# The order of loads at the head of each super of a scan: values and Gram rows against the decay rows

**Trace summary.** The page is one execution under the profiler, slowest core; times in us unless marked ns, Lnnn a source line. Parts: engine busy times, 40 slices in busy tenths (PEclk is TensorE's granted clock), DMA queues, the critical chain, the costliest instruction groups (busy, mean ns, idle before and its releaser), DMA issues. The chain is left out here.

```text
span 1287.8 us, 15776 instructions; the slowest of 8 cores (1257.7 to 1287.8 us)
## 1 busy us (share of the span) xinstructions
PE 990.7 (77%) x4311; PEld 613.3 (48%) x4311; DVE 896.0 (70%) x2347; ACT 603.4 (47%) x1547; POOL 607.4 (47%) x708
## 2 busy tenths in 40 slices
PE   1776766699999954887788786678768856858998
PEld 1332322268888841544454454345435534416484
DVE  5999989768888863677577676567957856883210
ACT  7999989455666623444344344333413422402110
POOL 0000000045455516666667774698689679752000
PEclk9777787799999987788787889676966967858999
DMA  2512212024684654444342336424542535108300
GB/s 82 180 66 79 80 62 73 31 94 149 195 218 155 176 144 129 132 132 132 107 123 91 107 108 204 164 87 159 178 125 108 205 92 171 74 1 334 143 1 17
DMA packets 117320, 157.92 MB, mean 123 GB/s; under 512 B 5760, under 2 KB 96992, under 8 KB 111856
## 3 DMA queue, kind: packets, MB, share of 16 engines
q1 hardware_dynamic: 115216, 138.55, 34.0%
q10 hardware_dynamic: 2016, 18.35, 4.3%
HBM read 129.97 MB, written 26.92 MB: 122 GB/s over the span
## 5 line engine op out<-in xcount | busy, mean ns | idle before, releaser
L1243 ACT ACTIVATE sc_X<-sc_pX,sc_mask 64x16 f32<-64x16 f32 (+4 forms) x768 | 138.5, 274 | 137.5 <-PE sc_pC L1139 134.1
L1175 PE MATMUL sc_pW<-sc_busy 128*128 128x512 bf16 x498 | 167.9, 468 | 23.8 <-DVE sc_KN L1423 23.8
L529 POOL TENSOR_TENSOR pr_wl<-ab_w,pr_wh 128x512 fp32r<-128x512 f32 x80 | 103.4, 1304 | 96.2 <-ACT pr_wh L601 96.2
L1313 DVE TENSOR_TENSOR sc_pC<-sc_zt,sc_pC 128x128 f32<-128x128 f32 (+5 forms) x126 | 51.6, 409 | 138.4 <-PE sc_pC L1139 111.5
L306 ACT ACTIVATE f_lev<-f_m,f_half_of,f_less 128x1024 uint16<-128x1024 int32 (+2 forms) x102 | 137.4, 1455 | 13.5 <-PE f_po L266 6.9
L257 PE MATMUL f_pgu<-f_xnT,f_lev 128*128 128x512 f32 (+1 forms) x176 | 105.9, 769 | 44.5 <-DVE f_lev L363 44.5
L706 DVE SCALAR_TENSOR_TENSOR pr_y<-pr_pp,pr_cw,pr_y 128x511 f32<-128x511 f32 (+1 forms) x144 | 95.0, 660 | 30.9 <-ACT pr_y L628 27.4
L576 PE MATMUL pr_pp<-pr_xh,pr_wl 128*128 128x512 f32 (+2 forms) x320 | 114.2, 357 | 0.0
L513 POOL MEMSET pr_half<- 128x4 f32 x1 | 0.1, 102 | 235.4 <-POOLq L119 235.4
L576 PE MATMUL pr_pp<-pr_xh,pr_wh 128*128 128x512 f32 (+2 forms) x320 | 111.1, 347 | 0.0
L576 PE MATMUL pr_pp<-pr_xl,pr_wh 128*128 128x512 f32 (+2 forms) x320 | 111.0, 347 | 0.0
(11 more groups left out here) (196 smaller groups left out, 2465.0 us busy)
## 6 DMA issues: line engine op xcount, KB each, us to landing
sc_Gr<-gk_d SPq DMA_DIRECT2D x64, 448.0 KB, 8.2
ab_w<-in_W ACTq DMA_DIRECT2D x14, 1280.0 KB, 6.2
sc_Gq<-gq_d SPq DMA_DIRECT2D x8, 2048.0 KB, 7.7
sc_Ab<-al_d SPq DMA_DIRECT2D x14, 1024.0 KB, 5.7
sc_b<-b_d SPq DMA_DIRECT2D x16, 512.0 KB, 5.2
f_idx<-in_idx SPq DMA_DIRECT2D x15, 512.0 KB, 4.3
ou_gu<-gu_d SPq DMA_DIRECT2D x1, 5504.0 KB, 33.2
gu_d<-f_lev SPq DMA_DIRECT2D x10, 512.0 KB, 2.9
```

Source lines behind the costliest of these rows:

```text
L529: pool.tensor_tensor(wl[h % 2][:, i, :, :], w[h % 2][:, i, :, :], wh[h % 2][:, i, :, :].bitcast(F32), ALU.subtract)\
L1175: pe.matmul(pW[:, :], busy[:, 0:P], busy[:, :], start=True, stop=True)
L1243: ins = act.activation(dst[..., n, :], src[..., n, :], ACT.Copy, scale=mask_[:, n:n + 1])
```

**Starting point.**

- time, median of 3 (lowest to highest): 1291.16 us (1289.72 to 1291.31)
- profiled execution: its time, and the span of its slowest core: 1289.52 us, 1287.8 us
- spans of the 8 cores: 1257.7 to 1287.8 us
- PE busy over the span: 990.7 us (77%)
- DVE busy: 896.0 us (70%)
- ACT busy: 603.4 us (47%)
- POOL busy: 607.4 us (47%)
- scan, 500 to 1160 us: PE, DVE, ACT, POOL busy: 496.91, 458.01, 239.42, 482.94 us of 660
- Gr loads (4 to a super): KB each, issue to landing: 448.0 KB, 8.2 us
- Ab load: 1024.0 KB, 5.7 us

**Computes.**

```python
def step(S, inp):                      # S: [heads, 128, 128]
    q_t, k_t, v_t, a_t, b_t = inp
    sk = einsum('ndq,nq->nd', S, k_t)
    err = sk - v_t
    S = S * a_t[:, :, None] - (b_t[:, None] * err)[:, :, None] * k_t[:, None, :]
    o_t = einsum('ndq,nq->nd', S, q_t)
    return (S, o_t)
x = x + 0.5 * ffn(layernorm(x))
x = x + attn(layernorm(x))             # projections, conv, silu, scan, norm, gate, Wo
x = x + 0.5 * ffn(layernorm(x))
```

**Modification.** In SP's loop over supers, the load of the next super's values comes right behind that of its keys, ahead of the wait for the turned decay row. The Gram rows are issued right behind the store of the decay row; the wait for that store and the broadcast load of `Ab` follow them. The load of the query Grams keeps its place at the end. Nothing is changed on the other engines.

```diff
                 if c < LAST:
                     load(c + 1)
+                    load_values(c + 1)
                 if c < LAST - 1:
 
                     sp.wait_ge(t_out, al_no(c) + 1)
                     sp.dma_start(al_d[c], aT[:, :]).then_inc(al_st, 16)
+                if c < LAST:
+                    load_grams(c + 1)
+                if c < LAST - 1:
+
                     sp.wait_ge(al_st, 16 * (c + 1))
                     for g in range(GR):
                         after(sp, s_dec[g], c)
                     sp.dma_start(Ab[:, :, :], al_d[c:c + 1].broadcast_to([P, N, D])).then_inc(al_ld, 16)
-                if c < LAST:
-                    load_grams(c + 1)
-                    load_values(c + 1)
-                    if is_q(c + 1):
-                        load_queries(c + 1)
+                if c < LAST and is_q(c + 1):
+                    load_queries(c + 1)
```

**Estimate beforehand.** The loop from decay row through the next super's loads to KN was taken to bound the scan. Fourteen supers at 2.3 us give about 32 us, the last loses 1 or 2: 1260 us, 8 in 10 between 1242 and 1280.

**After the run.** Faster: a run takes 3.1% less time than it did.

The change makes the kernel 3.1% faster: 1251.12 us (median of 4, 1246.74 to 1264.16) against 1291.24 us (1289.72 to 1292.36), a ratio of 0.9694 with a 95% interval of 0.9624 to 0.9765. All ratios, the averages of mean spans and the times of the two kernels with more filler matmuls leave disturbed (slow) executions out; the other medians do not.

What follows compares the result with a forecast made beforehand.

Steps and rivals of the forecast that it cites:

- At most about 45 us can be won, by who waits for GpSimd: Scan: VectorE's wait for KN without the first super, about 19 us, plus TensorE's 25 us for scaled keys, bound the gain.
- GpSimd waits 89.6 us for the values: Scan, GpSimd ahead of KN: it waits 89.6 us for the values, but what reaches other engines is less.
- KN 4 to 6 us earlier, about 3 us of it counting: Each super: KN ready 4 to 6 us earlier, about 3 us counting before VectorE, TensorE and ScalarE's own chain sets the pace.
- GpSimd is nearly full in supers with queries: Supers with queries: GpSimd has about 40 us of work in some 45, so only 2 to 3 us are won there.
- The Gram rows stay in the loop and gain by going ahead of the broadcast: SP's loads: Gram rows stay tied to the same event but go out 1.4 us earlier, without the 1 MB broadcast ahead.
- Fourteen supers at 2.3 us: Whole scan: fourteen supers, each 2.3 us shorter, give about 32 us.
- The last super loses 1 or 2 us, its Gram rows behind values that can't go out before GpSimd's output multiply: Last super: Gram rows stand behind values that can't be issued before 1095.38, losing 1 or 2 us.
- The way to the other side: Late broadcast holds state decay and keys; values' wait delays the store: about 1297 us; chance of slower 0.06.

**Why the prediction was right.**

The prediction was 1260 us (1242 to 1280), faster with a chance of 0.89. The measured time was 1251.12 us against 1291.24 us, 40 us less where 32 less one or two were forecast. The direction and the mechanism held. The rate for each super was put too low, the ceiling of the gain was right by the luck of the core it was read from, and the cause given for a loss in the last super did not occur.

The main cause, outright: the next super could not begin before GpSimd had made KN, its table of Gram rows multiplied by decays. KN needs the Gram rows, and GpSimd's program has the multiply of the values ahead of it; both loads were issued behind the store of the decay row and a 1 MB broadcast. Taking the values out of that sequence and putting the Gram rows ahead of the broadcast shortened the load leg, the part of a super from that store to the start of KF (GpSimd's second product of Gram rows, right behind KN), by 4.2 us in supers without queries (18.4 to 14.1 us, mean of 8 cores) and by 5.2 us in those with them (18.6 to 13.3). The period of a super, from one such store to the next, fell by 2.8 and 2.6 us, 35 us over thirteen periods.

Point by point:

- **At most about 45 us can be won, by who waits for GpSimd.** The forecast took VectorE's 29.0 us for KN without the 9.57 us of the first super, and TensorE's 25.4 us for the keys that GpSimd scales last, on the slowest core. There they fell to 12.7 and 3.1 us. But this is no ceiling, and that it came out near the gain is luck: in the mean of the cores the same reading gives 22.6 us (19.7 less the 9.6 of the first super, and 12.5), less than the 32 us forecast, and these waits fell by 19.3 us there while the span fell by 39.7. What the reading leaves out is that waits further down the chain shrink too: over thirteen periods VectorE's wait for GpSimd fell from 15.4 to 2.6 us, its wait for TensorE from 116.4 to 90.7 us.
- **GpSimd waits 89.6 us for the values.** Misread: this is the part of its waits that the profile puts down to the values. Another 46.0 us ahead of the same multiply are put down to VectorE instructions, though they too ended 5.1 to 6.6 us behind the issue of the values; in all it was 135.6 us. After the change it waited 72.4 us, for the Gram rows. The forecast did not use the figure in its sum.
- **KN 4 to 6 us earlier, about 3 us of it counting.** The leg gave 4.2 and 5.2 us, the period 2.8 and 2.6; the rest of the super grew by 1.4 and 2.7 us. Right. With the Gram rows moved ahead of the store too, the leg without queries fell by another 8.4 us and the period by only 0.8, and the wait for Gram rows from 61.2 to 14.5 us (mean of the cores): something else sets the pace then, and VectorE's and TensorE's own chain is the likely one. That GpSimd is nearly full in supers with queries isn't shown: it was busy for 36.5 of their 41.8 us after the change.
- **The Gram rows stay in the loop and gain by going ahead of the broadcast.** Right, and more important than the forecast had it. With the values alone moved, the kernel ran at 0.9874 of the one before; with the Gram rows alone, at 0.9937; with both, at 0.9611. KN waits for both loads, so while either stands behind the 1 MB broadcast, moving the other wins little. The broadcast took 5.7 us from issue to landing when it stood ahead of the Gram rows and 8.2 us behind them, the Gram rows 8.2 and then 7.2 us, and the values 5.6 us behind the Gram rows and 2.7 us with nothing ahead of them. On each DMA engine "descriptors are consumed in ring order" by the Trainium skill (DMA: Bandwidth & Descriptors, Queues, rings and completion order), and these times agree with that.
- **Fourteen supers at 2.3 us.** Mis-sized: that rate was below the forecast's own estimates (3, and with queries 2 to 3), and the supers measured 2.8 and 2.6 us.
- **The last super loses 1 or 2 us, its Gram rows behind values that can't go out before GpSimd's output multiply.** The mechanism did not occur. After the change these rows were issued late indeed, but next to nobody waited for them (1.49 and 0.73 us on two of the eight cores, nothing on the others). SP's queue, and below it GpSimd, last super, slowest core after:

```profile
1047.21 0.32 SPq L905 DMA_DIRECT2D sc_r<-v_d  x1
1047.63 4.40 SPq L896 DMA_DIRECT2D sc_Gr<-gk_d  x4
```

```profile
1055.32 1.26 POOL L983 TENSOR_TENSOR sc_r<-sc_r,sc_b 128x512 f32<-128x512 f32 x1
1056.63 3.57 POOL L1000 TENSOR_TENSOR sc_KN<-sc_Gr,sc_Dp 128x64 f32<-128x64 f32 x6
```

  GpSimd had its decays to multiply first and reached KN 9.00 us behind the issue, without idle time; no broadcast stands in the queue in this super. From the last store to the end the mean core took 4.5 us less: the load leg behind that store fell from 19.2 to 12.8 us, and what follows it grew by 1.9 us. That is the size forecast for a loss, but not by this wait; what it comes from is open.
- **The way to the other side** was that the broadcast lands too late for the state decay, and that the values' wait for GpSimd's output multiply delays the store. The first did not happen. GpSimd stood idle ahead of the state decay for 6.5 us in all on the slowest core, three times, each gap ending 19 us or more behind the issue of the broadcast, which landed at most 11.0 us behind its issue. The second happened; SP stood 92.6 us for that multiply. The view is SP's waits (waiter, releaser, us in total, times, longest):

```profile
SPq L58 <- POOL sc_Gq L1034: 92.6, 6, 16.6
```

  Most of that wait passes before a decay row is there to be stored. In two supers with queries of this core, though, the store went out right behind the values (841.20 behind 840.84, 924.10 behind 923.74), held by them; TensorE had turned the first of these rows at 837.34. It cost nothing that shows: behind that multiply GpSimd had decays and values to multiply, 10.6 and 10.9 us until KN, and in both supers the Gram rows had landed by then (KN begun at 851.30 and 934.47 without idle time).

The clock did not set the pace of the kernel before. With the change the granted clock rose from 0.824 to 0.874 of full speed in the supers without queries, and the forecast had said nothing of it. Filler matmuls (into a bank that nobody reads), added to the kernel before with its loads left as they were, raised the clock to 0.887 and left the period at 35.4 us against 35.6; VectorE's wait for TensorE fell by 10.7 us over seven periods and its wait for GpSimd rose by 12.3. TensorE's clock follows "how busy the PE has been recently" by the Trainium skill (TensorE: Matmul & The Clock Gate, Part 1), and the fill agrees with that. Once the loads are out of the way, the risen clock may well carry part of the gain: TensorE was busy for 192.4 instead of 203.6 us over the seven periods without queries, with the same instructions. How much of the 40 us comes by that way was not parted.

Open: why moving the Gram rows alone gave 8 us (0.9937, 0.99 to 0.9974), where the load leg did not shorten (19.0 and 18.3 us). The trace is of one of that kernel's longer executions (mean of the eight spans 1279.0 us, average 1272.5) and was set against a trace from another chip, where the kernel before is faster. Open too, though simple to try: making KN ahead of the multiply of the values on GpSimd.

**What to carry to other kernels.**

An issuing engine works its list in order, so a load behind a wait inherits that wait (here the values went out 10.20 us behind the store, and 9.86 us ahead of it once moved): list the loads by what they truly depend on, and put a small load with an early buffer ahead of any wait it doesn't need. Where an instruction waits for two loads, its own or that of the instruction ahead of it, price them together: the wait stands in the trace at the one that lands last, and moving that one alone hands the wait to the other (135.6 us for the values became 132.9 us for the Gram rows). Read what a late engine costs from who waits for it, not from how long it waits itself, but on all cores and not as a ceiling: the waits one step further down shrink too. And compare traces of the same chip where half a microsecond matters.

**What was not expected of the hardware.**

More filler work raised the granted clock by 0.06 and left the period of the scan within some half a microsecond, so a clock that is below full speed is no evidence that TensorE's speed is the limit. And a load's time from issue to landing depends on its place as much as on its size: the same 1024 KB broadcast took 5.7 us ahead of the Gram rows, 8.2 us behind them, and 4.7 us when they had gone out before the store (medians of the slowest core of each trace).
